# Adding the tile and the reloaded input on TensorE in the output projection, and turning two states before two other TensorE tasks

### Which function is being tuned?

```python
def _stage(x, i, ...):
    mu = x.mean((0, 2, 3)); var = x.var((0, 2, 3))
    xn = leaky_relu((x - mu) * rsqrt(var + EPS) * gamma + beta)
    u = xn.transpose(0, 2, 3, 1).reshape(B, L, C)
    un = layer_norm(u)
    xm, z = split(un @ W_in[i])
    xm = silu(causal_depthwise_conv(xm, 4 taps) + conv_b[i])
    dbl = xm @ W_xp[i]
    dt = softplus(dbl[..., :R] @ W_dt[i] + b_dt[i])
    # h = exp(dt * A) * h + dt * B * xm ;  y = sum over 16 states of h * C
    y = (ys + Dp[i] * xm) * silu(z)
    return u + y @ W_out[i]
residual = x
out = _stage(_stage(x, 0), 1) + residual
```

### Which lines change?

The output projection adds the tile to its PSUM bank by a matmul with the identity, and in stage 1 also the reloaded input. The residual addition and the final addition leave VectorE. The statistics of stage 0 read the bank; stage 1 has none. ScalarE copies the bank back to the tile where the tile is still needed: tiles 0 to 7 and 32 to 39. Gate moves from round 5 to 6 and step from 6 to 7 on TensorE; step, variance and gate change places with the turns and the sums of states. On ScalarE the decay of state 9's second half (in a bank) moves from round 8 to round 6, right behind the visit.

```diff
@@ -35,14 +35,14 @@
 DECAYS_AHEAD, PRODUCT_AHEAD = 4, 2
 
 PE_AT = dict(dbl=0, turn_rows=1, conv=((1, 0, 0), (1, 0, 1), (2, 0, 2), (2, 0, 3), (3, 1, 0), (3, 1, 1), (4, 1, 2), (4, 1, 3)),
-             gate=5, step=6, turn_x=9, back=10, out=12, centre=12, var=14, first_sums=3,
+             gate=6, step=7, turn_x=9, back=10, out=12, centre=12, var=14, first_sums=3,
              first_rows=1, first_conv=((2, 0, 0), (2, 0, 1), (3, 0, 2), (3, 0, 3), (3, 1, 0), (3, 1, 1), (4, 1, 2), (4, 1, 3)))
-ACT_AT = dict(first_silu=0, first_rows=1, rows=0, turned_rows=1, sums=2, visit=5, leaky=9, turned_x=9, history=12, square=13, spread=13, rstd=14,
+ACT_AT = dict(first_silu=0, first_rows=1, rows=0, turned_rows=1, sums=2, visit=5, leaky=9, turned_x=9, history=12, square=13, keep_sum=13, spread=13, rstd=14,
               scaled=((0, 6, 0), (0, 6, 1), (1, 6, 2), (1, 6, 3), (1, 7, 0), (2, 7, 1), (3, 7, 2), (3, 7, 3), (3, 8, 0),
                       (4, 8, 1), (10, 12, 0), (10, 12, 1), (10, 12, 2), (10, 12, 3), (11, 14, 0), (11, 14, 1), (11, 14, 2),
                       (12, 14, 3), (12, 15, 0), (12, 15, 1), (13, 15, 2), (13, 15, 3), (14, 1, 0), (14, 1, 1), (14, 1, 2), (14, 1, 3), (15, 3, 0), (15, 3, 1), (15, 3, 2), (15, 3, 3)),
-              visit_scaled=((8, 2), (8, 3)))
-DVE_AT = dict(first_normed=1, step_x=8, gated=11, residual=13, statistics=14, normed=15)
+              visit_scaled=((8, 2), (8, 3)), after_visit=9)
+DVE_AT = dict(first_normed=1, step_x=8, gated=11, statistics=13, normed=15)
 SP_AT = dict(store_bc=4, load_x=5)
 
 
@@ -246,6 +246,15 @@
 
             engine.wait_ge(S["scan_done"], OPEN + max(unit(t, n, h) - RING + 1, 0))
 
+        def sums_kept(t):
+
+            return min(t, NJ) + max(t - NCH, 0)
+
+        def out_read(engine, t):
+
+            engine.wait_ge(S["bn_stat"], OPEN + NCH + min(t, NCH))
+            engine.wait_ge(S["resid_done"], OPEN + sums_kept(t))
+
         def un_at(t, k):
 
             at = t % 2 * CH + k
@@ -340,7 +349,7 @@
 
                     def of(a, pattern, **kw):
                         return a[s:s + 1].rearrange(pattern, **kw)
-                    sp.wait_ge(S["resid_done"], OPEN + T0[s])
+                    sp.wait_ge(S["out_ready"], OPEN + T0[s])
                     sp.dma_start(w_z[:, :], of(W_in, "a c e -> (a c) e")).then_inc(w, 16)
                     sp.dma_start(cw_rows, of(conv_w, "a e k -> a (e k)").to_broadcast([P, E * TAPS])).then_inc(w, 16)
                     sp.dma_start(xp_raw[:, :, :], of(W_xp, "a (h p) r -> (a p) h r", p=P)).then_inc(w, 16)
@@ -377,7 +386,7 @@
                     if t >= NJ + 2:
                         sp.wait_ge(*x_again(t - 2))
                     if t - XRING >= NJ:
-                        sp.wait_ge(S["bn_stat"], OPEN + NCH + t - XRING + 1)
+                        sp.wait_ge(S["out_ready"], OPEN + t - XRING + 1)
                     sp.dma_start(XS[:, t % XRING, :], x_in[:, b, j * CH:(j + 1) * CH]).then_inc(x_again(t)[0], 16)
 
                 def load_attention():
@@ -421,7 +430,7 @@
                     if t in THIRD:
                         pe.wait_ge(S["rows_ready"], OPEN + t - 1)
                     elif t not in FIRST and t not in SECOND:
-                        pe.wait_ge(S["resid_done"], OPEN + t - 3)
+                        out_read(pe, t - 3)
                         pe.wait_ge(S["dtx_copied"], OPEN + (t - 1) * 2)
                     mm(var_bank(t)[:, :], mean_w[:, :], SQ[:, :], start=True, stop=True).then_inc(S["var_ready"], 1)
 
@@ -468,7 +477,7 @@
                         pe.wait_ge(S["var_ln"], OPEN + t + 1)
                     else:
                         pe.wait_ge(S["var_ln"], OPEN + min(t + 2, end))
-                        pe.wait_ge(S["resid_done"], OPEN + max(t - 2, 0))
+                        out_read(pe, max(t - 2, 0))
                         pe.wait_ge(S["rows_ready"], OPEN + t)
                     for h in range(HALVES):
                         pe.wait_ge(S[f"xm_ready{h}"], OPEN + t + 1)
@@ -555,7 +564,7 @@
                     if has2:
                         pe.wait_ge(S["dtx_copied"], OPEN + (t + 2) * 2 + h + 1)
                     elif h == 0:
-                        pe.wait_ge(S["resid_done"], OPEN + t)
+                        out_read(pe, t)
                     else:
                         pe.wait_ge(S["y_done"], OPEN + t * HALVES)
                     pe.wait_ge(S["diagonals"], OPEN + (stage_of(t) + 1) * HALVES)
@@ -569,7 +578,11 @@
 
                     pe.wait_ge(S["y_done"], OPEN + (t + 1) * HALVES)
                     for h in range(HALVES):
-                        last = mm(prep[1][:, :], w_out[:, h, :], yg[:, h, :], start=h == 0, stop=h == HALVES - 1)
+                        mm(prep[1][:, :], w_out[:, h, :], yg[:, h, :], start=h == 0, stop=False)
+                    last = mm(prep[1][:, :], ident[:, :], tile(t), start=False, stop=t < NCH)
+                    if t >= NCH:
+                        pe.wait_ge(*x_again(t))
+                        last = mm(prep[1][:, :], ident[:, :], XS[:, t % XRING, :], start=False, stop=True)
                     last.then_inc(S["out_ready"], 1)
 
                 def ssm(s, q):
@@ -587,8 +600,17 @@
                         for at, h, k in AT["first_conv" if q == 0 else "conv"]:
                             if has2 and m == at and h == 0:
                                 conv(t + 2, h, k)
+                        if has1 and m == AT["step"]:
+                            step(t + 1, 0)
+                        if has3 and m == AT["var"]:
+                            var(t + 3)
                         if turn:
                             turn_back(*nxt, 1)
+                        if has1 and m == AT["gate"]:
+                            gate(t + 1, 0, has2)
+                            gate(t + 1, 1, has2)
+                        if has1 and m == AT["step"]:
+                            step(t + 1, 1)
                         if q and m < 2:
                             gather(t - 1, N - 2 + m)
                         if m == AT["first_sums"]:
@@ -599,12 +621,6 @@
                         for at, h, k in AT["first_conv" if q == 0 else "conv"]:
                             if has2 and m == at and h == 1:
                                 conv(t + 2, h, k)
-                        if has1 and m == AT["gate"]:
-                            gate(t + 1, 0, has2)
-                            gate(t + 1, 1, has2)
-                        if has1 and m == AT["step"]:
-                            step(t + 1, 0)
-                            step(t + 1, 1)
                         if has1 and m == AT["turn_x"]:
                             turn_x(t + 1, 0)
                             turn_x(t + 1, 1)
@@ -615,8 +631,6 @@
                             project(t - 1)
                         if has3 and m == AT["centre"]:
                             centre(t + 3)
-                        if has3 and m == AT["var"]:
-                            var(t + 3)
 
                 for s in range(STAGES):
                     t0, end = T0[s], T0[s] + COUNT[s]
@@ -810,6 +824,11 @@
                     for h in range(HALVES):
                         act.copy(y_T[:, h, :], y_bank[h][:, :]).then_inc(S["sums_copied"], 1)
 
+                def keep_sum(t):
+
+                    act.wait_ge(S["out_ready"], OPEN + t + 1)
+                    act.copy(tile(t), prep[1][:, :]).then_inc(S["resid_done"], 1)
+
                 def soft_visit(t):
 
                     act.preload_act_table_set(SOFTPLUS_TABLES)
@@ -825,9 +844,11 @@
                     for m in range(N):
                         ahead = (t, m + DECAYS_AHEAD) if m + DECAYS_AHEAD < N else (t + 1, m + DECAYS_AHEAD - N)
                         nxt = (t, m + 1) if m + 1 < N else (t + 1, 0)
+                        if has1 and m == AT["visit"] + 1:
+                            half_decay(t, AT["after_visit"])
                         if ahead[0] < end:
                             decays(*ahead)
-                        if nxt[1] not in TURNED + MIXED and nxt[0] < end:
+                        if nxt[1] not in TURNED + MIXED and nxt[0] < end and not (has1 and nxt[1] == AT["after_visit"]):
                             half_decay(*nxt)
                         if m == 0 and q:
                             keep(t - 1, N // GROUP - 1)
@@ -844,6 +865,8 @@
                             turned_rows(t + 1)
                         if q and m == AT["sums"]:
                             copy_sums(t - 1)
+                        if q and m == AT["keep_sum"] and (t <= NJ or t > NCH):
+                            keep_sum(t - 1)
                         for at, n, b in AT["scaled"]:
                             of = t if at < n else t + 1
                             if m == at and of < end:
@@ -888,6 +911,7 @@
                     act.wait_ge(S["bn_ln_done"], OPEN + s + 1)
                     go(bn_rs, bn_ln, ACT.Exp, scale=-0.5).then_inc(S["bn_rstd"], 1)
                     act.wait_ge(S["bn_part"], OPEN + 3 * (s + 1))
```

(25 more changed lines are left out.)

### What did one profiled run look like?

How to read it: one execution, slowest core, us unless ns; L and a number is a source line. 1 busy time by engine, 2 the same in 40 slices (tenths; PEclk the granted TensorE clock), 3 DMA queues, 4 the chain that set the end, 5 groups by cost and what they waited for, 6 DMA issues and landing times. The chain is left out here.

```text
span 2533.2 us, 36291 instructions; the slowest of 8 cores (2519.1 to 2533.2 us)
## 1 busy us (share of the span) xinstructions
PE 2113.4 (83%) x10745; PEld 1339.9 (53%) x10745; DVE 2193.3 (87%) x2434; ACT 2097.6 (83%) x4126; POOL 1913.4 (76%) x994
## 2 busy tenths in 40 slices
PE   3788888888888888888888888768788876899998
PEld 1455555555555555555555555544555555544432
DVE  4799999999999999999999999974999999377775
ACT  2999999999999999999999999847999986466661
POOL 0699999999999999999999999973999999200000
PEclk9899999999999999999999999988999998999999
DMA  5666667767776677667766776735666664000000
GB/s 159 144 166 157 150 159 170 167 153 162 169 167 152 160 170 167 152 160 169 166 154 158 168 166 153 164 76 116 153 158 167 159 148 108 9 1 0 1 1 17
DMA packets 79841, 335.47 MB, mean 132 GB/s; under 512 B 10632, under 2 KB 12832, under 8 KB 58912
## 3 DMA queue, kind: packets, MB, share of 16 engines
q1 hardware_dynamic: 79648, 333.17, 56.1%
HBM read 290.15 MB, written 42.99 MB: 132 GB/s over the span
## 5 line engine op out<-in xcount | busy, mean ns | idle before, releaser
L1118 POOL TENSOR_TENSOR hc<-work,bc_ring 128x1024 f32<-128x1024 f32 x640 | 1509.1, 2369 | 143.8 <-DVE work L980 140.7
L980 DVE TENSOR_TENSOR_SCAN work<-work,kept,bank 128x512 f32<-128x512 f32 x840 | 1042.9, 1263 | 81.3 <-issue 81.3
L546 PE MATMUL bank<-ident,hc 128*128 128x128 f32 x5120 | 663.1, 278 | 53.6 <-POOL hc L1118 51.2
L546 PEld LDWEIGHTS bank<-ident,hc 128*128 128x128 f32 x5120 | 586.7, 144 | 132.9 <-POOL hc L1118 81.0
L775 ACT ACTIVATE work<-dt_s,A_s 128x512 f32<-128x512 f32 x960 | 651.2, 716 | 1.6 <-POOL hc L1118 1.1
L760 ACT ACTIVATE scaled<-dtx_T,B_T 128x256 f32<-128x256 f32 (+1 forms) x1280 | 529.7, 476 | 0.0
L531 PE MATMUL bank<-ident,scaled 128*128 128x128 f32 x2240 | 331.9, 279 | 180.8 <-DVE work L980 92.8
L1108 POOL TENSOR_TENSOR bp<-dtx,bc_ring 128x512 f32<-128x512 f32 x320 | 409.9, 1281 | 61.5 <-DVEq L1070 48.5
L531 PEld LDWEIGHTS bank<-ident,scaled 128*128 128x128 f32 x2240 | 252.4, 142 | 363.6 <-ACT scaled L760 202.0
L980 DVE TENSOR_TENSOR_SCAN work<-bank,kept,bp 128x512 f32<-128x512 f32 x280 | 354.9, 1267 | 0.0
L459 PE MATMUL bank<-un,w_cv 128*128 128x512 f32 x640 | 309.8, 610 | 0.0
(11 more groups left out here) (194 smaller groups left out, 2178.6 us busy)
## 6 DMA issues: line engine op xcount, KB each, us to landing
bc_ring<-bc_rows_dram SPq DMA_DIRECT2D x158, 1024.0 KB, 7.4
bc_ring<-bc_rows_dram SPq DMA_DIRECT2D x80, 768.0 KB, 6.4
bc_rows_dram<-xp_rows SPq DMA_DIRECT2D x40, 1024.0 KB, 7.5
bc_ring<-bc_rows_dram SPq DMA_DIRECT2D x80, 512.0 KB, 4.8
XS<-in_x_dram SPq DMA_DIRECT2D x32, 256.0 KB, 7.3
work<-in_x_dram SPq DMA_DIRECT2D x2, 2048.0 KB, 19.7
XO<-in_x_dram SPq DMA_DIRECT2D x1, 2048.0 KB, 10.6
bc_ring<-in_x_dram SPq DMA_DIRECT2D x1, 2048.0 KB, 28.6
```

What stands on the lines that cost most here:

```text
L546: last = mm(y_bank[h][:, b * P:(b + 1) * P], hc[:, g % HRING, h, b * P:(b + 1) * P], ident[:, :], is_transpose=True, start=n == 0 and b == ...
L980: dve.tensor_tensor_scan(slot, decay, update, kept[:, k:k + 1] if t % NJ else zero_c, ALU.mult, ALU.add).then_inc(S["scan_done"], 1)
L1118: TT(hc[:, g % HRING, :, :], work[:, g % WRING, :, :], spread_row(t, c_row(n)).rearrange("p (o c) -> p o c", o=1).to_broadcast([P, HALVES, ...
```

### What were the times without the change?

| quantity | value |
|---|---|
| median of 3 runs | 2537.79 us |
| profiled execution: its time, its span | 2535.01 us, 2533.2 us |
| VectorE busy over the span | 2193.3 us (87%) |
| ScalarE busy | 2097.6 us (83%) |
| TensorE matmul busy | 2113.4 us (83%) |
| GpSimd busy | 1913.4 us (76%) |
| idle before the 840 scans that read a kept state and a bank | 81.3 us |
| same, in 1,100 us of stage 0 (400 to 1,500 us, 22 tiles) | 47.0 us |
| ScalarE's wait for the variance matmul there | 28.9 us |
| GpSimd's wait for scans there | 69.5 us |
| granted TensorE clock, 800 to 1,200 us | 1.00 |

### Faster or slower?

The kernel now needs 0.88% less time.

The kernel took 2515.32 us (median of 4 runs, 2509.24 to 2516.28) against 2538.22 us before in the same comparison. The ratio is 0.9912 with a 95% interval of 0.9888 to 0.9936: faster by 0.9%, and 33 us above the forecast of 2482 us. Some executions, whatever the kernel, take some per cent longer at a lower granted clock on some cores; all medians and ratios here are of the others.

What follows compares the result with a forecast made beforehand. The prediction took VectorE to set the pace in the two stages. From 2537.8 us it took 28 us for the additions and 40 us for the gaps, giving 2470, then added back 12 us: 2482 us, between 2455 and 2515.

Steps and rivals of the forecast that it cites:

- VectorE sets the pace, so an addition removed from it is saved: In the two stages VectorE, 380.4 of 400 us busy, was taken to set the pace, so all removed additions count.
- The two gaps of VectorE close and half of that is kept: Gaps before the scans of states 7 and 8, 1.10 and 1.35 us, should close: some 40 of at most 81 us.
- The adds, 28 us: Residual addition off VectorE in 40 tiles, final addition in 8: 48 x 0.66 = 32 us, about 28 us after overlap.
- The extra matmul finds room: On TensorE the added matmul of about 0.5 us a tile was expected to fit in without cost.
- The variance matmul saves part of a wait, which offsets the later visit: Variance matmul ahead of its turn saves part of ScalarE's 28.9 us wait in 22 tiles, offsetting a visit ending later.
- GpSimd and ScalarE as limits: GpSimd, 374.7 of 400 us busy, caps the gain at about 120 us; 12 us taken back for both engines' little slack.
- The strongest way to the other side: Gate behind a scan-dependent turn delays visit, step and decays over 1.5 us a tile: about 2565 us; chance of slower 0.07.

### Why was the prediction right about the side and wrong about the size?

**The outcome.** The change gave 22.9 us (2538.2 to 2515.3), nearly all of it work taken off VectorE: on the slowest core its busy time fell by 23.5 us and its idle time by 2.3 us. The main cause of the small gain is that VectorE's idle time, of which 40 us were to be saved, only moved, to where it waits for a step that now comes later and for matmuls that ran at half clock. With one sum of 1.04 us moved out of TensorE's way to that step, the kernel took 2482.6 us. By the scans, stage 0 gave 11.3 us (1618.8 to 1607.5) and stage 1 10.1 us (416.2 to 406.1). The adds alone gave 0.54% (2520.8 us), the reordering alone cost 0.36% (2541.6 us), and together they gave 0.88%.

**"VectorE sets the pace, so an addition removed from it is saved": wrong in stage 0.** VectorE was busy 380 of 400 us, but what held a tile was a loop through three engines. ScalarE's Ln waited 1.39 us for the variance matmul; this stood on TensorE behind a turn that needs VectorE's scan of state 14; ScalarE then came late to its visit to the other tables, gate held up the turn of state 7, and VectorE waited there. With the adds alone the tile stayed at 50.36 us and the first gap of VectorE grew from 1.10 to 1.64 us. As the timelines read, the statistics had moved into the place of the residual addition ahead of the scan of state 14, and the place that came free lay behind it, where the loop doesn't pass. Moving the variance matmul ahead of that turn, with nothing else of the reordering, took the tile to 49.51 us and the kernel to 2495.4 us. That shows that the wait for the variance matmul held the tile.

**"The two gaps of VectorE close and half of that is kept": the step that failed.** The forecast counted 40 of at most 81 us as kept; the idle time of VectorE fell by 2.3 us. Before, it had 1.10 + 1.35 = 2.45 us of idle time in a steady tile. After, it had 0.39 + 0.79 + 0.35 + 0.46 = 1.99 us in every one, and in most a fifth wait on top, of up to 0.46 us and in some tiles of 1.41 us; the mean, by the median of the cores, was 2.40 us before and 2.41 us after. Three things hold the new gaps.

- *The late step.* The turns put ahead need VectorE's scans, and gate and step stand behind them, so that a new loop arises: scan of state 6, turn, gate, a sum, turn, step, turn, step (6.4 us on TensorE), softplus and copy on ScalarE, VectorE's multiplication with the step 7.6 us after the first turn began, and then VectorE's work up to the next tile's scan of state 6, some 42 us. It was seen beforehand that step would come later and that VectorE would wait for it, for 1 to 1.4 us; the sum of a state inside the row was not counted. With that one sum, 1.04 us, moved behind step, the tile fell by 0.91 us to 49.15 us and the kernel to 2482.6 us. This run shows the loop.
- *Two late decays*, 0.35 and 0.46 us a tile. The forecast has no term for them. They did not shrink when step came earlier; no run tried what holds them, and the decay of state 9, which the change moves right behind the visit, was never moved alone.
- *The half clock.* The forecast has no term for the clock, which was 1.00 before. In the full change every steady tile had a stretch at half clock, and where it fell on the matmuls of round 10, the gate's multiplication on VectorE waited for them. Tiles that had the full clock there took 49.53 to 49.56 us, those with half clock over a part 49.72 to 50.12 us, those with half clock over all about 51.05 us. The median tile of 50.06 us is 0.5 us above the first kind, some 16 us over the 31 tiles of stage 0 (an estimate; no run of this order kept the clock up).

**Why the parts don't add up.** In the old loop the residual addition was replaced by the statistics, so its removal gave nothing there. In the new loop VectorE's additions count: at full clock the tile is 50.14 us with the reordering alone and 49.55 us with the adds as well, 0.6 us less for an addition of 0.66 us. The reordering alone would have gained 0.2 us a tile at full clock (50.14 for 50.36); its half-clock stretches made that a loss (50.74 us). Compared with the adds and the variance alone (2495.4 us), the rest of the reordering, the later gate and step and the earlier decay together, cost about 20 us. At full clock the two kernels are level (49.51 and 49.55 us), so in stage 0 this price is that of the half clock.

**The adds, 28 us: too high by their place, partly too low by their size.** In stage 0 the adds alone gave 1.1 us between the first and the last scan. In stage 1 they gave 9.8 us (416.2 to 406.4), for 8 tiles with two additions each. The final addition, which reads two operands from SBUF, was priced at 0.66 us like the one that reads a bank. On the slowest core six of the eight took 1.45 us, and GpSimd was multiplying when they began; the two that began while GpSimd stood idle took 0.67 and 0.69 us. What loop held stage 1 wasn't tried.

**"The extra matmul finds room": about right, but its price was half.** Its 0.5 us is a quarter of the gate's 1.96 us, which are four records but only two matmuls. The identity matmul too shows as two records of 592 ns, about 0.9 us from its start to the next task's. Left out of the full change together with the second one of stage 1, the kernel took 2507.9 us; the difference of 7 us is hardly clear of the noise, and the scans show 4 us of it, 0.4 in stage 0 and 3.6 in stage 1.

**"The variance matmul saves part of a wait, which offsets the later visit": right in size.** From 400 to 1,500 us ScalarE's wait for the variance fell from 28.9 to 0.3 us, and its waits for gate and step rose from 4.0 to 24.9 and from 22.0 to 29.5 us.

**GpSimd and ScalarE as limits: not reached as full engines.** The kernel with the sum moved does the same work on all engines and reaches 2482.6 us; that it equals the forecast's number is chance, since the forecast was for another order.

**The strongest way to the other side,** gate behind a turn that needs a scan, and with it a later visit, at a price of more than 1.5 us a tile, did not come about: the reordering alone gained 0.2 us a tile at full clock. That it was slower in the end (2541.6 us) had another cause, the half clock.

The Trainium skill, "PSUM — Partial Sum Buffer", section "Engine vs sequencer instructions", says that matmuls start and complete in program order and that the other engines' queues are strictly first in, first out. The trace agrees: with the turn of state 7 waiting 0.41 us for a scan, until 901.0 us, gate started only behind it, though ScalarE had left its bank at 900.8 us. By that rule a task that waits for another engine makes everything behind it wait for that engine too.

### What carries over to other kernels?

An engine that is 95% busy doesn't set the pace if it still waits in every tile: follow the loop of waits once around all engines, and count only work that lies on it. Before a waiting task is moved ahead of another on an in-order engine, ask what the task itself waits for, because whatever stands behind it inherits that wait; here one matmul moved (the variance) gave 25 us beyond the adds, and the rest of the reordering cost about 20 us. When the row that binds is known, take foreign work out of it first: one sum of 1.04 us moved off it gave 33 us. And look at the spread of the tiles before explaining their mean: 49.55, about 50.1 and 51.05 us in one kernel told what the clock cost, which no run of the whole kernel did.

### What did the runs show of the hardware that was not expected?

In these runs the TensorE clock went with the order of the work and not with its amount. With the adds alone the granted clock of the stretch from 150 to 1550 us is 1.00; with the same matmuls in the new order it is 0.96, and with the reordering alone 0.95:

```profile
150.00:1550.00 1400.00, 1251.40 (x6883) 849.40 (x6882) 1332.89 (x1344) 1318.25 (x2654) 1319.32 (x672) 0.96 0.70 163
```

This is the full change. Removing 1 or 2 us of TensorE work a tile left the mean clock at 0.95. In the full change each of tiles 3 to 27 has a stretch at half clock, 1.2 instead of 2.4 GHz. One of them, by windows of the full change:

```profile
907.00:908.00 1.00, 1.00 (x7) 0.74 (x7) 0.80 (x1) 0.63 (x2) 1.00 (x1) 0.95 1.03 229
908.00:911.00 3.00, 3.00 (x16) 3.00 (x15) 2.42 (x4) 2.97 (x6) 3.00 (x3) 0.50 0.74 149
911.00:912.00 1.00, 1.00 (x10) 1.00 (x9) 1.00 (x3) 1.00 (x4) 1.00 (x1) 0.84 0.89 238
```

This one began at the end of the row that had kept TensorE busy from 901 us on, and the tile it lies in took 49.55 us: here it cost nothing. Others begin later in the tile, in or just after a wait of TensorE of 2.3 us ahead of the matmuls of round 10 (a wait of 1.2 us before the change). These make VectorE wait for those matmuls, 0.2 to 0.5 us, and 1.41 us where two stretches follow each other and the tile takes 51.05 us. So what half clock costs depends on what stands under it. With the sum moved behind step, 28 of tiles 9 to 27 on all cores had no stretch at all and took 48.66 to 48.68 us; 48 had one early in the tile only and took the same. The Trainium skill, "TensorE: Matmul & The Clock Gate", section "HAM oscillation — how this bites in real kernels", tells of a clock that falls where TensorE waits between bursts. The trace agrees for the stretches at the 2.3 us wait, and not for the one above, which followed work without a gap.
